# Gate and up products in plain fp32, and batch 1's ranks, x1 and q placed earlier

**Trace summary.** The page is one execution under the profiler, slowest core; times in us unless marked ns, Lnnn a source line. Parts: engine busy times, 40 slices in busy tenths (PEclk is TensorE's granted clock), DMA queues, the critical chain, the costliest instruction groups (busy, mean ns, idle before and its releaser), DMA issues.

```text
span 120.0 us, 2690 instructions
## 1 busy us (share of the span) xinstructions
PE 112.8 (94%) x982; PEld 86.4 (72%) x982; DVE 92.0 (77%) x194; ACT 73.7 (61%) x161; POOL 51.4 (43%) x105
## 2 busy tenths in 40 slices
PE   5998999899999999999999999999999999999920
PEld 5976756685455654655566577999999999999920
DVE  6599599987888888988852357975996799965672
ACT  0866685586988978988767573445465524645200
POOL 7952033489798938669302000222433204422211
PEclk9999999999999999999999999999999999999999
DMA  1847698000000000000000000000000000100001
GB/s 39 257 142 267 193 428 343 3 0 0 3 8 0 0 0 5 0 0 5 0 0 0 5 0 0 0 0 5 0 0 0 3 0 8 44 0 0 5 0 44
DMA packets 2877, 5.43 MB, mean 45 GB/s; under 512 B 432, under 2 KB 2224, under 8 KB 2480
## 3 DMA queue, kind: packets, MB, share of 16 engines
q1 hardware_dynamic: 2000, 4.40, 10.6%
q10 hardware_dynamic: 864, 0.85, 2.1%
HBM read 4.99 MB, written 0.26 MB: 44 GB/s over the span
## 4 chain that ended last, share of the span: by engine, by line
PE 81%; issue 5%; DVE 5%; DMA 4%; ACT 1%; POOLq 1%; POOL 1%; DVEq 0%
PE ring L1162 21%; PE o_bank L1086 15%; PE e_bank L1179 11%; PE ring L1028 9%; PE e_bank L1062 7%; DMA x_sb<-x_rows_dram 4%; PE e_bank L945 2%; PE e_bank L1071 2%; PE e_bank L928 2%; PE o_bank L928 1%; PE e_bank L946 1%; PE e_bank L950 1%; PE e_bank L1074 1%; PE e_bank L1123 1%; PE e_bank L982 1%
## 5 line engine op out<-in xcount | busy, mean ns | idle before, releaser
L876 DVE TENSOR_REDUCE neg_max<-ring 128x2 f32<-128x1024 f32 x32 | 38.2, 1222 | 6.0 <-PE ring L1028 5.8
L514 ACT ACTIVATE probs<-e_bank 128x512 f32<-128x512 f32 x64 | 34.3, 596 | 8.6 <-PE e_bank L1062 8.0
L407 POOL TENSOR_TENSOR x<-x,scaled 128x256 f32<-128x256 f32 x14 | 10.4, 744 | 30.7 <-ACT scaled L558 17.8
L1086 PE MATMUL o_bank<-probs,v_aug 128*32 128x256 f32 x256 | 20.2, 391 | 0.0
L1062 PE MATMUL e_bank<-q_max,k_band 32*128 32x256 f32 x128 | 18.8, 325 | 0.3 <-ACT q_max L505 0.3
L1179 PE MATMUL e_bank<-wd_sb,ctx_sb 128*128 128x128 f32 x140 | 18.3, 274 | 0.0
L1179 PEld LDWEIGHTS e_bank<-wd_sb,ctx_sb 128*128 128x128 f32 x140 | 17.0, 191 | 0.0
L1028 PE MATMUL ring<-k_band,q_band 32*128 32x512 f32 x64 | 16.0, 494 | 0.0
L818 DVE SCALAR_TENSOR_TENSOR silu<-tanh_sb,ring 128x512 f32<-128x512 f32 x18 | 12.3, 684 | 4.7 <-ACT tanh_sb L542 4.4
L826 DVE TENSOR_TENSOR ctx_sb<-ring,silu 128x512 f32<-128x512 f32 x18 | 12.4, 691 | 3.6 <-PE e_bank L1179 3.2
L558 ACT ACTIVATE scaled<-e_bank,weight 128x128 f32<-128x128 f32 x24 | 7.5, 366 | 11.8 <-PE e_bank L1179 11.8
(11 more groups left out here) (172 smaller groups left out, 203.6 us busy)
## 6 DMA issues: line engine op xcount, KB each, us to landing
wg_sb<-w_gate_dram SPq DMA_DIRECT2D x1, 1152.0 KB, 5.0
wu_sb<-w_up_dram SPq DMA_DIRECT2D x1, 1152.0 KB, 8.6
wd_sb<-w_down_dram SPq DMA_DIRECT2D x1, 1152.0 KB, 10.9
ctx_sb<-ctx_t_dram ACTq DMA_DIRECT2D x2, 256.0 KB, 5.5
flip_sb<-x_flip_dram SPq DMA_DIRECT2D x2, 128.0 KB, 5.1
x_sb<-x_rows_dram ACTq DMA_DIRECT2D x1, 128.0 KB, 4.3
x_sb<-x_rows_dram SPq DMA_DIRECT2D x1, 128.0 KB, 5.2
out_dram<-x SPq DMA_DIRECT2D x1, 128.0 KB, 1.8
```

The costliest lines, as they stand in the source:

```text
L407: nc.gpsimd.tensor_tensor(x2_b, x2_b, scaled[:, m % 2, :], ALU.add).then_inc(added, 1)
L514: nc.scalar.activation(probs[:, w % 3, 2 * jp + half, :, :], src[:, :].rearrange("p (c t) -> p c t", c=2), ACT.Exp, scale=SCALE).then_inc( ...
L876: nc.vector.tensor_reduce(neg_max[:, g, t, 2 * jp:2 * jp + 2], ring[n % 2][:, :, :], AX.X, ALU.max, negate=True).then_inc(maxima, 1)
L1086: last = nc.tensor.matmul(o_bank[32 * j:32 * j + 32, 0:T], v_aug[:, b, 2 * cp + cc, 4 * I_OF[s] + j, :], probs[:, w % 3, j, cc, :], start= ...
```

**Old kernel.**

| what | before |
| --- | --- |
| median of 3 runs | 121.64 us (121.59 to 122.12) |
| the profiled execution's own time | 121.73 us |
| its span in the trace | 120.0 us |
| TensorE (PE) busy | 112.8 us, 94% |
| weight loads (PEld) busy | 86.4 us, 72% |
| VectorE (DVE) busy | 92.0 us, 77% |
| ScalarE (ACT) busy | 73.7 us, 61% |
| GpSimd (POOL) busy | 51.4 us, 43% |
| PE's share of the chain that ended last | 81% |

**Task.**

```python
x = _layernorm(x + _L0_attn_ref(x, ...))            # only a row's rank among 256 router values matters here
x = _layernorm(x + _L0_xattn_ref(x, ctx_1024, ...)) # 16 heads of width 8, softmax over 512 context rows
x = _layernorm(x + _L0_ffn_ref(x, ...))             # one shared expert and 8 routed ones, top 2

def _expert(x, Wg, Wu, Wd):                         # Wg, Wu: 256 x 128; Wd: 128 x 256
    return jax.nn.silu(x @ Wg.T) * (x @ Wu.T) @ Wd.T
out = shared
for e in range(8):
    out = out + cw[..., e:e + 1] * _expert(x, Wg[e], Wu[e], Wd[e])
```

**Change tried.**

- Gate and up are one fp32 product each for every 128 rows of the weights, in place of three F32R terms. The splits of the weights on GpSimd and of x2 on VectorE and ScalarE are gone, and so are their waits.
- Batch 1's ranks are made in the head: its row products and the spreading of its values on VectorE between the two `k_lo_of`, its transposes on TensorE ahead of batch 0's q, its ranks ahead of step 0.
- Its residual on GpSimd stands first in line, its statistics on VectorE stand after step 2 in place of step 5, its x1 transposed and q in steps 6 and 7 in place of 9 and 10. The copies of k and q are dealt over the steps anew.
- FILLED keeps steps 6 and 7, and one constant product stands before x2's transpose in place of three.

```diff
-SIDE = {0: (("k0", 1),), 1: (("k0", 2),), 2: (("k0", 3), ("q0", 1)), 3: (("k1", 0), ("q0", 2)),
-        4: (("k1", 1), ("k1", 2)), 5: (("k1", 3),), 8: (("q0", 3),), 9: (("x1T", 1),), 10: (("q1", 0),), 14: (("q1s", 0),),
-        18: (("q1s", 1),)}
-
-FILLED = (6, 7, 8)
+SIDE = {0: (("k0", 1),), 1: (("k0", 2),), 2: (("k0", 3), ("k1", 0)), 3: (("q0", 1), ("k1", 1)), 4: (("q0", 2), ("k1", 2)),
+        5: (("k1", 3),), 6: (("x1T", 1),), 7: (("q1", 0),), 8: (("q0", 3),), 9: (("q1s", 0),), 14: (("q1s", 1),)}
+
+STATS_1 = 2
+
+FILLED = (6, 7)
...
-        rank_bank = (e_bank[0], o_bank)
+        rank_bank = (e_bank[0], e_bank[2])
...
-            done = 0
+            residual_1()
             split_q(0)
             for g in range(B * SETS):
+                if g == 1:
+                    split_q(1)
                 max_parts(g)
                 if g == 0:
-                    residual_1()
                     power(1, TT).then_inc(rstd_ready, 1)
...
-                for i in range(done, min(2 * FFNS, done + (0, 3, 3, 3, 3, 3, 3, 0)[g])):
-                    split_weights(i)
-                    done = i + 1
...
-                if n == 0:
-                    spread_weights(1)
...
             k_lo_of(0)
+            link(row_dots(1))
+            for t in range(TT, 2 * TT):
+                last = nc.vector.tensor_scalar(rw_wide[:, t, :], all_one[:, 0:P], rw[:, t:t + 1], None, ALU.mult)
+            last.then_inc(rw_ready, 1)
             k_lo_of(1)
-            row_dots(1).then_inc(rw_dots, 1)
             q_first_band()
+            rank_rows(1)
...
-            def split_x2t():
+            def copy_x2t():
                 src = chain_src("x2T", 0)
-                nc.vector.tensor_copy(x2t_hi[:, 0, :], src[:, 0:T]).then_inc(x2t_hi_ready, 1)
...
                 nc.vector.tensor_copy(x2t[:, 0, :], src[:, 0:T]).then_inc(x2t_ready, 1)
...
-                if n == 3:
-                    rank_rows(1)
-                if n == 5:
+                if n == STATS_1:
                     dve.wait_ge(residual_ready, 1)
                     statistics_of(pre_ln, TT)
                     variance_of(TT)
...
+            spread_rows(1)
             q_proj_into(q_bank, 0).then_inc(q_full, 1)
             v_proj(1, range(SC))
...
                 if b == 0:
-                    keep_busy(dst, 3)
+                    keep_busy(dst, 1)
...
                 for c in range(IC):
-                    for k, (w, x) in enumerate(((hi, x2t_hi), (lo, x2t_hi), (hi, x2t_lo))):
-                        if k == 2:
-                            pe.wait_ge(x2t_split, b + 1)
-                        last = nc.tensor.matmul(dst[f % 2][:, T * c:T * c + T], w[:, e, P * c:P * c + P], x[:, b, :],
-                                                start=(k == 0), stop=(k == 2))
+                    last = nc.tensor.matmul(dst[f % 2][:, T * c:T * c + T], w[:, e, P * c:P * c + P], x2t[:, b, :],
+                                            start=True, stop=True)
                 last.then_inc(full, 1)
...
-                if n == 2:
-
-                    pe.wait_ge(v_ready, 2)
-                    spread_rows(1)
```

More of the change, by code:

```diff
@@ L117, in decoder_layer @@
         wd_sb = sb("wd_sb", [P, FFNS, IC, D])
-        wg_hi, wg_lo, wu_hi, wu_lo = (sb(n, [P, FFNS, INNER], F32R) for n in ("wg_hi", "wg_lo", "wu_hi", "wu_lo"))
         ident = sb("ident", [P, P])
@@ L170, in decoder_layer @@
         x2t = sb("x2t", [P, B, T])
-        x2t_hi, x2t_lo = sb("x2t_hi", [P, B, T], F32R), sb("x2t_lo", [P, B, T], F32R)
         logits = sb("logits", [P, TT, EXPERTS])
@@ L229, in decoder_layer @@
         h_ready, ht_ready, attn_ready = sem("h_ready"), sem("ht_ready"), sem("attn_ready")
-        x2_ready, x2t_ready, x2t_hi_ready, x2t_split, logits_ready, e_neg_ready = (
-            sem(n) for n in ("x2_ready", "x2t_ready", "x2t_hi_ready", "x2t_split", "logits_ready", "e_neg_ready"))
-        w_lo = sem("w_lo")
+        x2_ready, x2t_ready, logits_ready, e_neg_ready = (sem(n) for n in ("x2_ready", "x2t_ready", "logits_ready", "e_neg_ready"))
         g_full, u_full, y_full = sem("g_full"), sem("u_full"), sem("y_full")
@@ L338, in residual_2 @@
                     last.then_inc(x1_bo_ready, 1)
[L340 to L347, removed]
             def max_parts(g):
@@ L382, in _ @@
                 if g == 2:
-                    split_q(1)
                     link(nc.gpsimd.memset(earlier8[:, :, :, :], 1.0))
@@ L464, in q_first_hi, with spread_weights @@
                 nc.scalar.copy(q_band[:, 0, 0, :], q_first).then_inc(q_first_ready, 1)
-            def spread_weights(b):
-                act.wait_ge(rw_dots, b + 1)
-                for t in range(TT * b, TT * b + TT):
+            def spread_weights():
+                act.wait_ge(rw_dots, 1)
+                for t in range(TT):
                     last = nc.scalar.activation(rw_wide[:, t, :], all_one[:, 0:P], ACT.Copy, scale=rw[:, t:t + 1])
@@ L531, in copy_x2t @@
                 nc.scalar.copy(x2t[:, 1, :], e_bank[2][:, 0:T]).then_inc(x2t_ready, 1)
-                nc.scalar.copy(x2t_hi[:, 1, :], e_bank[2][:, 0:T]).then_inc(x2t_hi_ready, 1)
             def exp_logits(b):
@@ L564, in _ @@
             v_ones(1)
-            spread_weights(0)
+            spread_weights()
             first_band_weights()
@@ L774, in copy_ht @@
                 nc.vector.tensor_scalar(ht[:, :], src[:, 0:T], bv_sb[:, :], None, ALU.add).then_inc(ht_ready, 1)
-            def split_x2t():
+            def copy_x2t():
                 src = chain_src("x2T", 0)
-                nc.vector.tensor_copy(x2t_hi[:, 0, :], src[:, 0:T]).then_inc(x2t_hi_ready, 1)
-                dve.wait_ge(x2t_hi_ready, 1)
-                nc.vector.tensor_tensor(x2t_lo[:, 0, :], src[:, 0:T], x2t_hi[:, 0, :].bitcast(F32),
-                                        ALU.subtract).then_inc(x2t_split, 1)
                 nc.vector.tensor_copy(x2t[:, 0, :], src[:, 0:T]).then_inc(x2t_ready, 1)
[L785 to L789, removed]
             def add_router_bias(b):
@@ L888, in _ @@
             normalize(x2, pre_ln, 0, 1, x2_ready)
-            split_x2t()
+            copy_x2t()
             add_router_bias(0)
@@ L907, in _ @@
                     normalize(x2, pre_ln, TT, 2, x2_ready)
-                if n == CHAIN_AT[1][3]:
-                    x2_low()
                 if n == CHAIN_AT[1][4]:
@@ L1035, in take_slot @@
                 if i == 0:
-                    pe.wait_ge(x1t_ready, 1)
+                    pe.wait_ge(rank_done, 2)
                 elif i == 1:
@@ L1139, in router @@
                 pe.wait_ge(x2t_ready, b + 1)
-                if b == 1:
-                    pe.wait_ge(x2t_hi_ready, 2)
                 for t in range(TT):
@@ L1149, in up @@
                 b, e = divmod(f, FFNS)
[L1150 to L1155, removed]
+                w, name, dst, full, used = {"gate": (wg_sb, "wg", g_bank, g_full, silu_done),
+                                            "up": (wu_sb, "wu", u_bank, u_full, hidden_ready)}[part]
+                if f == 0:
+                    pe.wait_ge(ld[name], 16)
+                    if part == "gate":
+                        pe.wait_ge(maxima, STEPS_ATT)
+                pe.wait_ge(x2t_ready, b + 1)
                 if f >= 2:
@@ L1222, in _ @@
                     if n == FILLED[0]:
-                        pe.wait_ge(rank_done, 2)
+                        pe.wait_ge(v_ready, 2)
                     keep_busy(o_bank, 2)
```

**After the run.** The kernel now needs 3.8% more time.

The changed kernel takes 126.29 us (median of 4 runs, 126.26 to 126.58) against 121.73 us before (121.59 to 122.12): the ratio is 1.0375, with a 95% interval of 1.0345 to 1.0404. That is 4.56 us slower. The profiled execution took 126.58 us, 0.3 us above the median, and its span is 124.9 us.

The account below looks back on a forecast made before the run. TensorE was taken to bound the kernel where the products change, from about 67 us to 110 us. The sum was 121.6 + 5.4 for fp32 products - 1.8 given back = 125.2 us, range 124.1 to 126.3 us.

Parts of the forecast that it names:

- The price of a product: Expert gate and up: plain fp32 product 0.43 us against 0.355 us for three terms; 1.72 us per expert, 5.4 us over 18.
- That nothing absorbs it: Expert stage: all 5.4 us lies on the path; TensorE has no idle time, and the removed splits were off it.
- The strongest way to the other side: Expert products: fp32 inside a run costs no more than three terms, only savings remain, about 119.8 us; chance of faster 0.07.
- The constants before x2's transpose: Before x2's transpose: four of six constant records go, saving nearly 0.5 us.
- what the rest gives back: Outside the expert products: rank moves, step 8's filler, steps 6 to 10 and x2's constants together save 1.8 us.
- two rank instructions of 0.48 us: Steps 0 to 6: batch 1's ranking moves into VectorE's 1.11 us idle before its first maxima, net about 0.7 us saved.
- The delay of the head: Head: new row work and transposes delay step 0 by about 0.2 us.
- The constants of step 8: Step 8: the 0.44 us filler goes; with steps 9 and 10 shorter, 6 and 7 longer, about 0.6 us saved together.

**Why the prediction was right, and which of its terms were not.**

**The main cause.** Gate and up are slower in plain fp32, and TensorE is the whole path of the expert stage. With the fp32 products alone in the kernel before, it took 127.14 us against 121.83 us; with the three terms put back in the changed kernel, it took 121.26 us against 126.29 us. So the products, with the splits that they make needless, cost 5.0 to 5.3 us, and without them the change would have been a gain of 0.5%.

**The price of a product: right.** The forecast took it from the one fp32 product of the same shape in the kernel before, batch 0's q: two records, 0.43 us, against three F32R records of 0.118 us. The forecast for an expert was 1.72 us in place of 1.42 us and 5.4 us for 18 experts; the chain shows 1.73 us, and the stage from the first gate product to the end of the span grew by 5.56 us. Records alone mislead here: 8 in place of 12 look like less work, but a plain fp32 record of 256 columns takes 0.216 us and an F32R one 0.118 us. An fp32 product is thus worth 0.432 / 0.118 = 3.7 F32R terms, and three are cheaper. The Trainium skill, page "FP8 and Floating Point Precision", section "TensorE Precision Notes", counts true fp32 as four passes through the array. The trace comes near that, at 3.7, if one F32R product is one pass; it shows an fp32 product as two records.

**That nothing absorbs it: right.** The forecast said that TensorE has no idle time among the experts and that the splits lie off its path. TensorE was busy all 20.00 us of a 20 us stretch of expert steps, before and after. GpSimd lost 19.5 us of work with the splits, and the kernel before with the splits taken away and fp32 products in place of the terms still took 5.31 us more, against the 5.4 us forecast for the products. Only in the new order of the work did a split cost anything: with the three terms put back, it held up the maxima on GpSimd by about 0.9 us and step 13 by 0.27 us.

**The strongest way to the other side** was that one row of 0.43 us overstates an fp32 product inside a run of them. It did not: eight records in a row take 0.216 us each.

**The constants before x2's transpose: right.** Forecast nearly 0.5 us, measured 0.45 us.

**The step that failed: what the rest gives back was put at 1.8 us, and 0.66 to 0.85 us came.** By the traces it is 0.66 us, by the medians 0.85 us (127.14 us with the fp32 products alone, 126.29 us with the whole change).

- The forecast said that VectorE is about as full as TensorE in steps 0 to 6, so that taking two rank instructions of 0.48 us out of them is worth 0.7 us net of the longer head, 0.9 us without it. They went, and steps 0 to 5 became 0.28 us shorter. TensorE set these steps, its constant products included: before, it was busy all 8.60 us from 13.80 to 22.40 us, and VectorE 7.67 us; afterwards VectorE waited for the score ring, 0.16 to 0.85 us in each of the steps 5 to 8. TensorE's own work in steps 0 to 5 did shrink: batch 1's transposes (0.22 us) went to the head, and one constant product (0.22 us) fell away with the new order of the copies. That is enough to explain the 0.28 us; no run takes the ranks alone out of these steps.
- The delay of the head was put at 0.2 us. From batch 0's transposed x1 to step 0 it took 3.47 us in place of 3.16 us, so 0.31 us, with 0.33 us for batch 1's transposes in between. Another 0.15 us of the later start of step 0 lies ahead of that, where runs with an unchanged head differ as much (the transposes of x1 start at 10.43 to 10.70 us). That 0.15 us would make most of the gap between 0.66 and 0.85 us.
- The constants of step 8, and x1, q and copies moved among steps 6 to 10, were put at 0.6 us together, the constants at 0.44 us of it. Steps 6 to 18 became 0.39 us shorter: the constants alone gave 0.24 us by step 10, in the kernel before with fp32 products. The shorter step 18 (1.25 us in place of 1.91 us) is no gain beyond that, as its copies of q moved to step 14.

The total was forecast at 125.2 us, in a range of 124.1 to 126.3 us; 126.29 us is just inside its upper edge, mostly because so little came back; the products themselves took 5.56 us by the traces where 5.4 us were forecast. That the time stayed inside the range was luck; the mechanism and the size of the loss were not.

**What to carry to other kernels.**

Price a change of number format by the time of a record times the records, both read from rows of the same shape; the count of instructions says nothing. On a path that one engine fills, each term is paid in full until the next engine is reached: with the third F32R term left out, 72 records of 0.118 us went, 8.5 us of TensorE's time, and the kernel became 6.14 us faster, as VectorE's routing and statistics then stood on the path around batch 1's router. A second engine that is busy for most of a stretch (VectorE 7.67 of 8.60 us) does not bound it for that reason; before work is moved off it, see whether the first engine waits for it there. And when work is moved from one step to another, compare the two kernels behind the last step that it touches: one shorter step shows only where it was.

**What the runs showed of the hardware.**

Weight loads fell from 176 to 128 in 20 us of expert steps, and from 20.00 to 18.56 us of busy time, and still fewer experts were done in it: fewer loads brought no time. Whether its load or its columns set the 0.118 us of an F32R product, no run here shows. At 128 columns a plain fp32 record of the down product takes 0.89 / 8 = 0.111 us, at 256 columns a record of gate and up takes 0.216 us: nearly twice the time for twice the columns. A constant product that fills a wait is free only while it is shorter than the wait that it fills: before x2's transpose four records more cost 0.45 us, their whole time, and the four of step 8 cost 0.24 us, about half of it.
